# Attention weights split into half-precision parts on their rows and turned by DMA instead of TensorE

### Which function is being tuned?

```python
# x, ctx: (16, 128, 256) f32; mask: (16, 128, 128); 16 heads of 64
q, k, v = heads(layernorm(x) @ WQ.T + bq), heads(ctx @ WK.T + bk), heads(ctx @ WV.T + bv)
scores = where(mask == 0, -32767, q @ k.T / 8)
P = softmax(scores)
x = x + concat(P @ v) @ WO.T + bo
h = layernorm(x)
w, e = top_k(softmax(h @ router), 4);  w = w / sum(w)
out = x + sum over 4 experts of w * (gelu(h @ up[e]) @ down[e])
```

### Which lines change?

P is no longer turned by TensorE. ScalarE rounds the exponentials where they lie, in their rows, to the high half; GpSimd subtracts for the low half; a transposing DMA turns both halves of one batch row (128 x 1024 f16) into `pt`, which has two buffers, the second in an area of the experts' weights that is not yet used. The f32 exponentials have one buffer instead of two, so the masking of a step waits for the split of the step before. TensorE's order changes: the output projection (`wo`) stands behind the projection of K, P V behind it, the logits behind P V. VectorE takes the statistics of the next pair's x a step earlier. The DMAs of a pair are spread over its four steps, and GpSimd's lists are cut into parts.

```diff
-            def p_transpose(i, g, b):
-                dst = open_t(i, g, f"p{b}")
-                pe.wait_ge(exp_done, 8 * (HG * i + g - 1) + 4 * b + 4)
-                for j in range(GH):
-                    last = pe.transpose(dst[:, j * SEQ:(j + 1) * SEQ], probs[:, (g - 1) % 2, b, j, :], ident[:, :])
-                last.then_inc(t_full, 1)
...
+            def turn_probs(i, g):
+                n = HG * i + g
+                for b in range(2):
+                    sp.wait_ge(p_split, 2 * n + b + 1)
...
+                    sp.dma_start_transpose(pt[g % 2][:, b, :, :, :].rearrange("p s h q -> p (s h) q"),
+                                           halves[:, b, :, :, :].rearrange("p s h k -> p (s h k)")).then_inc(p_turned[b], 16)
+
+            def slot(i, g):          # SP
...
+                if g == 1 and real_pair(i, -1) and (not isinstance(i, int) or i + 1 <= EARLY):
+                    load_mat(i + 1)
+                turn_probs(i, g)
+                if g == 0 and real_pair(i, 2):
...
+                    sp.dma_start(x_in[:, :, :], two(x_rows, i + 2)).then_inc(x_loaded, 16)
+                if g == 1 and real_pair(i, -1):
+                    x2_out(i)
+                    sp.dma_start(x_res[:, :, :], two(x_rows, i)).then_inc(res_loaded, 16)
+                if g == 2 and real_pair(i, -1):
                     halves_out(i)
...
             def pv(i, g):            # TensorE
...
-                    pe.wait_ge(t_lo_done, t_use(i, g, f"p{b}") + 1)
+                    pe.wait_ge(p_turned[b], 16 * (HG * i + g))
...
             def slot(i, g):          # TensorE
...
-                if real(i, g - 1):
-                    p_transpose(i, g, 0)
                 if real(i, g + 3):
                     project(HG * i + g + 3, ahead, 0)
-
-                if real(i, g - 1) and not real(i, g + 3):
-                    p_transpose(i, g, 1)
+                if real(i, g + 3):
+                    project(HG * i + g + 3, ahead, 1)
                 if real(i, g - 2):
                     wo(i, g)
-                if real(i, g - 1) and real(i, g + 3):
-                    p_transpose(i, g, 1)
-                if real(i, g + 3):
-                    project(HG * i + g + 3, ahead, 1)
+                if real(i, g - 1):
+                    pv(i, g)
                 if "logits" in bank_uses(i, g):
                     logits(i, g)
-                if real(i, g - 1):
-                    pv(i, g)
+                if "list" in bank_uses(i, g):
+                    lists(i, g, "list")
...
             def probs_high(i, g, b): # ScalarE
...
-                act.activation(pt_hi[:, b, :, :].rearrange("p a b -> p (a b)"), trans_bank[t_bank(i, g, f"p{b}")][:, :],
-                               ACT.Copy).then_inc(t_hi_done, 1)
+                n = HG * i + g
+                if not isinstance(n, int) or n >= 1:
+                    act.wait_ge(p_turned[b], 16 * n)
+                act.wait_ge(exp_done, 8 * n + 4 * b + 4)
+                act.activation(halves[:, b, 0, :, :], probs[:, b, :, :], ACT.Copy).then_inc(p_hi_done, 1)
...
             def mask_scores(i, g, b):  # VectorE
...
+                if not isinstance(i, int) or HG * i + g >= 1:
+                    dve.wait_ge(p_split, 2 * (HG * i + g) + b - 1)
...
             def slot(i, g):          # VectorE
...
-                if real(i, g - 1) and not places:
-                    probs_low(i, g, 0)
-                    probs_low(i, g, 1)
...
+                if g == HG - 1 and real_pair(i, 2):
+                    x_stats(i + 2)
...
+            def probs_low(i, g, b):  # GpSimd
+                pool.wait_ge(p_hi_done, 2 * (HG * i + g) + b + 1)
+                apart(pool)
+                pool.tensor_tensor(halves[:, b, 1, :, :], probs[:, b, :, :], halves[:, b, 0, :, :],
+                                   ALU.subtract).then_inc(p_split, 1)
```

More of the change, by code:

```diff
@@ L77, in made @@
     return not isinstance(i, int) or 0 <= i < EARLY
-SPLIT_USES = ("z", "p0", "p1", "xn")
+SPLIT_USES = ("z", "xn")
 LIST_USES = ("list", "last", "last_ranks")
@@ L88, in bank_uses @@
     if isinstance(i, int) and i == PAIRS:
-        return (["z", "p0", "p1"], ["z"], ["ranks"],
+        return (["z"], ["z"], ["ranks"],
                 ["logits", "last_ranks", "list", "last", "table0", "table1", "table2"])[group]
@@ L93, in bank_uses @@
         uses.append("z")
-    if real(i, group - 1):
-        uses += ["p0", "p1"]
     if group == 3 and real_pair(i, -1):
@@ L192, in xattn_ffn @@
         x2 = sb("x2", [P, 2, D], F32)
-        probs = sb("probs", [P, 2, 2, GH, SEQ], F32)
-        pt = sb("pt", [P, 2, 2, GH, SEQ], F16)
-        pt_hi, pt_lo = pt[:, 0, :, :, :], pt[:, 1, :, :, :]
+        probs_area = sb("probs_area", [P, 2, 2 * GH * SEQ], F32)
+        probs = probs_area[:, 0, :].rearrange("p (b h k) -> p b h k", b=2, h=GH)
+        halves = probs_area[:, 1, :].bitcast(F16).rearrange("p (b s h k) -> p b s h k", b=2, s=2, h=GH)
+        pt_even = sb("pt_even", [P, 2 * 2 * GH * SEQ], F16)
+        pt = [flat.rearrange("p (b s h q) -> p b s h q", b=2, s=2, h=GH)
+              for flat in (pt_even[:, :], e_w[:, SHARED - 1, 0, :])]
         z = sb("z", [P, 2, GH, DK], F32)
@@ L284, in xattn_ffn @@
         table = sb("table", [1, TILES], I32)
-        probs_flat = probs[:, :, :, :, :].rearrange("p s b h k -> p (s b h k)")
+        probs_flat = probs_area[:, :, :].rearrange("p s n -> p (s n)")
         act_f = probs_flat[:, 0:1024].rearrange("p (s n t) -> p s n t", s=2, n=2)
         act_hi = probs_flat[:, 1024:2048].bitcast(F16).rearrange("p (q n t) -> p q n t", q=4, n=2)
-        act_lo = pt[:, :, :, :, :].rearrange("p a b h k -> p (a b h k)").rearrange("p (q n t) -> p q n t", q=4, n=2)
+        act_lo = pt_even[:, :].rearrange("p (q n t) -> p q n t", q=4, n=2)
         xt = moving[:, :, :, :, :].rearrange("p k n c t -> p (k n c t)").rearrange(
@@ L333, in xattn_ffn @@
         exp_done = sem("exp_done")
+        p_hi_done, p_split = sem("p_hi_done"), sem("p_split")
+        p_turned = [sem(f"p_turned{b}") for b in range(2)]
         inv_done = sem("inv_done")
@@ L450, in turn @@
                                        gathered[:, t % 2, 0:subs(t), :].rearrange("p s n -> p (s n)")).then_inc(xt_turned, 16)
-            def trip(i):
-                if real_pair(i, 2):
+            def turn_probs(i, g):
+                n = HG * i + g
+                for b in range(2):
+                    sp.wait_ge(p_split, 2 * n + b + 1)
+                    apart(sp)
+                    if not isinstance(n, int) or n >= 1:
+                        sp.wait_ge(p_turned[b], 16 * n)
+                        apart(sp)
+                    if not isinstance(n, int) or n >= 2:
+                        sp.wait_ge(pv_done, 2 * (n - 2) + b + 1)
+                        apart(sp)
+                    sp.dma_start_transpose(pt[g % 2][:, b, :, :, :].rearrange("p s h q -> p (s h) q"),
+                                           halves[:, b, :, :, :].rearrange("p s h k -> p (s h k)")).then_inc(p_turned[b], 16)
+            def slot(i, g):
+                if g == 0 and real_pair(i, 1) and not (isinstance(i, int) and i == 0):
+                    sp.wait_ge(penalty_ready, i + 1)
+                    apart(sp)
+                    sp.dma_start(mask_in[:, :, :], two(mask_rows, i + 1)).then_inc(mask_loaded, 16)
+                if g == 1 and real_pair(i, 2):
+                    sp.wait_ge(ctx_ready, i + 2)
+                    apart(sp)
+                    sp.dma_start(ctxt[:, :, :], ctx_rows[:, :, bass.ds((i + 2) * TOK, TOK)]).then_inc(ctx_loaded, 16)
+                if g == 1 and real_pair(i, -1) and (not isinstance(i, int) or i + 1 <= EARLY):
+                    load_mat(i + 1)
+                turn_probs(i, g)
+                if g == 0 and real_pair(i, 2):
                     sp.wait_ge(xn_done, 2 * i + 4)
@@ L501, in _ @@
             sp.dma_start(mask_in[:, :, :], mask_rows[:, 2:4, :]).then_inc(mask_loaded, 16)
-            trip(0)
-            with sp.Fori(1, PAIRS - 2) as i:
-                trip(i)
+            for i in range(2):
+                for g in range(HG):
+                    slot(i, g)
+            with sp.Fori(2, PAIRS - 2) as i:
+                for g in range(HG):
+                    slot(i, g)
             for i in range(PAIRS - 2, PAIRS):
-                trip(i)
+                for g in range(HG):
+                    slot(i, g)
             sp.wait_ge(proj_full, 3 * STEPS)
@@ L595, in pv @@
                 for b in range(2):
-                    pe.wait_ge(t_lo_done, t_use(i, g, f"p{b}") + 1)
+                    pe.wait_ge(p_turned[b], 16 * (HG * i + g))
+                    part = pt[(g - 1) % 2]
                     for j in range(GH):
@@ L599, in pv @@
                         v = slice(h * DK, (h + 1) * DK)
-                        last = three(z_bank[:, (GH * b + j) * DK:(GH * b + j + 1) * DK], pt_hi[:, b, j, :],
```

(76 more changed lines are left out.)

30 lines of the change are left out of this document (2 added, 28 removed).

### What does the profiler show before the change?

How to read it: one execution, slowest core, us unless ns; L and a number is a source line. 1 busy time by engine, 2 the same in 40 slices (tenths; PEclk the granted TensorE clock), 3 DMA queues, 4 the chain that set the end, 5 groups by cost and what they waited for, 6 DMA issues and landing times.

```text
span 758.0 us, 21875 instructions
## 1 busy us (share of the span) xinstructions
PE 688.1 (91%) x7117; PEld 600.8 (79%) x7118; DVE 451.2 (60%) x1409; ACT 440.4 (58%) x1141; POOL 334.1 (44%) x359
## 2 busy tenths in 40 slices
PE   4889989899898989776999999999999999999995
PEld 3668878778787878665888888888888888888874
DVE  4768888888878788883568655444443333333322
ACT  4667877777777868562574555455544444444332
POOL 3103134737372928172554455345435544544422
PEclk9999999999999999998999999999999999999999
DMA  8400212131312112022765655466345533543531
GB/s 292 146 16 19 102 46 104 36 111 35 111 35 97 48 55 55 1 57 56 166 133 123 139 88 118 118 139 132 61 70 83 78 62 68 83 74 46 62 57 22
DMA packets 77718, 63.42 MB, mean 84 GB/s; under 512 B 50176, under 2 KB 72448, under 8 KB 75488
## 3 DMA queue, kind: packets, MB, share of 16 engines
q1 hardware_dynamic: 62880, 35.68, 18.4%
q0 software_dynamic: 13632, 18.62, 16.0%
q10 hardware_dynamic: 1152, 8.39, 3.2%
HBM read 37.77 MB, written 13.50 MB: 68 GB/s over the span
## 4 chain that ended last, share of the span: by engine, by line
PE 74%; DVE 11%; ACT 6%; issue 5%; DMA 2%; SPq 0%; DVEq 0%; POOLq 0%; POOL 0%; ACTq 0%
PE bank L523 23%; PE bank L525 22%; PE bank L524 22%; PE bank L563 3%; PE bank L539 2%; ACT probs L915 2%; DVE probs L1133 1%; DVE xn L1166 1%; ACT v_hi L951 1%; DVE zt_lo L1116 1%; PE bank L555 1%; ACT e_w L946 1%; ACT pt L924 1%; PE bank L569 1%; DVE e_w L1148 1%
## 5 line engine op out<-in xcount | busy, mean ns | idle before, releaser
L523 PE MATMUL bank<-moving,e_w 128*128 128x256 f16 (+1 forms) x880 | 234.4, 269 | 15.6 <-issue 5.7
L525 PE MATMUL bank<-moving,e_w 128*128 128x256 f16 (+1 forms) x880 | 234.5, 268 | 0.0
L524 PE MATMUL bank<-moving,e_w 128*128 128x256 f16 (+1 forms) x880 | 233.9, 268 | 0.0
L1494 DVE TENSOR_TENSOR pt<-probs 128x512 f16<-128x512 f32 (+1 forms) x156 | 100.5, 644 | 216.1 <-ACT probs L1063 216.1
L1062 ACT ACTIVATE probs<-bank 128x512 f16<-128x512 f32 (+1 forms) x156 | 87.2, 559 | 212.2 <-PE bank L525 211.2
L1805 POOL DMA_INDIRECT out<-y_rows,place_id x71 | 114.7, 1616 | 182.8 <-DVE y_rows L1503 151.5
L523 PE MATMUL bank<-e_w,probs 128*128 x568 | 155.0, 273 | 0.0
L524 PE MATMUL bank<-e_w,probs 128*128 x568 | 155.0, 273 | 0.0
L525 PE MATMUL bank<-e_w,pt 128*128 x568 | 154.8, 273 | 0.0
L523 PEld LDWEIGHTS bank<-moving,e_w 128*128 (+1 forms) x880 | 86.6, 98 | 31.9 <-issue 20.3
L915 ACT ACTIVATE probs<-probs,low 128x128 f32<-128x128 f32 x256 | 99.2, 391 | 7.3 <-DVE low L1133 7.3
(11 more groups left out here) (218 smaller groups left out, 1320.2 us busy)
## 6 DMA issues: line engine op xcount, KB each, us to landing
stage<-in_expert_w SPq DMA_DIRECT2D x8, 1024.0 KB, 4.9
stage<-in_expert_w ACTq DMA_DIRECT2D x8, 1024.0 KB, 7.4
e_w<-in_attn_w SPq DMA_DIRECT2D x3, 768.0 KB, 8.1
rows_in<-in_x SPq DMA_DIRECT2D x8, 256.0 KB, 4.6
rows_in<-in_ctx_t SPq DMA_DIRECT2D x8, 256.0 KB, 2.7
x_res<-in_x SPq DMA_DIRECT2D x8, 256.0 KB, 2.9
out<-x SPq DMA_DIRECT2D x8, 256.0 KB, 2.2
normed<-x2h SPq DMA_DIRECT2D x8, 256.0 KB, 2.3
```

The source lines that it names most:

```text
L523: pe.matmul(dst, left_hi, right_hi, start=first, stop=False, skip_group_check=check)
L524: pe.matmul(dst, left_hi, right_lo, start=False, stop=False, skip_group_check=check)
L525: return pe.matmul(dst, left_lo, right_hi, start=False, stop=last, skip_group_check=check)
L1494: dve.tensor_tensor(act_lo[:, q, :, 0:width], act_f[:, q % 2, :, 0:width], act_hi[:, q, :, 0:width], ALU.subtract).then_inc(act_ready, 1)
```

### What were the times without the change?

| what | value |
|---|---|
| median of 3 runs | 762.97 us (761.97 to 764.83) |
| the profiled execution | 759.76 us, span 758.0 us |
| TensorE busy, whole span | 688.1 us (91%) |
| VectorE, ScalarE, GpSimd busy | 451.2, 440.4, 334.1 us |
| 200 to 250 us: TensorE, VectorE, ScalarE, GpSimd busy | 45.93, 43.01, 37.33, 25.15 us of 50 |
| 300 to 350 us: TensorE, VectorE, ScalarE, GpSimd busy | 35.16, 37.40, 27.93, 25.10 us of 50 |
| 400 to 760 us: TensorE, VectorE, ScalarE, GpSimd busy | 341.58, 145.97, 163.17, 163.65 us of 360 |

### What happened to the run time?

Faster: a run takes 0.79% less time than it did.

The changed kernel took 755.9 us (median of 7 runs, 754.11 to 759.47) against 762.55 us before (759.87 to 764.83): ratio 0.9921, interval 0.9901 to 0.9942. The gain is 6.7 us.

The account below looks back on a forecast made before the run. TensorE was taken to set the order in the attention stage, busy most of each step. Gains of 28 and 15 us less 20 us lost made 23 us, giving 740 us, range 720 to 767 us.

Parts of the forecast that it names:

- 28 us of TensorE's work: Attention stage: taking out eight transposes of P a step saves TensorE 0.87 us a step, 28 us over 32 steps.
- 15 us of its waits: Attention stage: half of TensorE's 14.7 us of idle waits counted as possible gain, about 15 us over 32 steps.
- 20 us lost to a weight load: The 1 MB weight load before a step's two turns can delay them about 3 us in each of seven pairs.
- room for: GpSimd takes over two subtractions a step, 1.165 us each, 2.3 us a step, which it was said to have room for.
- 12 to 13 us: Estimated time from a step's scores to its turned P, leaving 1 or 2 us before P V of the next step.
- All of it lies on the path: Claim that all 28 us of TensorE's transposes of P, over 32 steps, lie on the path.
- the 43 us: Gain set against the 48 us loss in the slower case: TensorE's 28 us of work and 15 us of waits.
- the forecast's other side: Turned P late by 1.5 us every step, queueing behind DMAs and GpSimd's lists: 48 us lost, about 768 us; slower 0.14.

### Why was the prediction wrong?

The time forecast was 740 us; it came out at 755.9 us, a gain of 6.7 us where about 23 were expected. The sum was 28 us of TensorE's work and 15 us of its waits gained, and 20 us lost to a weight load. Nothing was set down for GpSimd's new work; that step failed, and the three terms did not come out as priced either. That the time lies within the stated 720 to 767 us is not owed to the sum.

**The main cause: the subtraction moved to GpSimd took back 29 us.** With GpSimd's subtraction for the low halves of P cut to 8 columns (the low halves then stay zero) and everything else of the change in place, the kernel took 726.7 us; with it, 755.9. The prediction gave GpSimd's 2.3 us a step no price, since it had "room for" them. The size was right (1.156 us for each of the two a step, 1.165 forecast) and the room was an average over the stage that said nothing of the order. Of the way from a step's scores to its turned P the prediction estimated 12 to 13 us; in the pair from 220.59 us on it was 16.8, 16.3, 15.2 and 13.8 us to the landing of the second turn. From the moment VectorE has written the slots of a pair, from which GpSimd makes the lists of the routing (235.9 us), to the end of its jobs in step 4 (262.9 us), GpSimd was busy 24.7 of 27.0 us after the change. There lists, subtractions of P, the mask and the weights follow each other in one queue. Whether another order in that queue would cost less was not tried. The chain of waits of the changed kernel runs through it (start, duration, what):

```profile
249.71 2.65 POOL e_w L397 x4
252.35 1.13 POOL probs_area L1717
...
253.66 1.23 SPq L467
...
254.99 3.13 DMA x2t<-x2h
...
261.63 1.44 DVE tied L1224
...
266.52 2.26 DVE xn L1173 x2
```

Four comparisons for the lists hold up P's subtraction, behind it wait the turn of P and that of x2 (the tokens after attention, which the routing reads), then the logits and the routing, then x's normalising, and then the slots again, from which the next lists start. It is a loop around the pair, and a link made shorter can run into the next hindrance. Issuing x2's turn earlier shortened step 4 by 1.05 us and lengthened step 1 by 0.8, where an operation of the routing now stood still against GpSimd's subtraction of weights, 2.10 instead of 0.29 us; the kernel stayed at 756.4 us. Giving P's signal ahead of the full subtraction gave 760.5 us. The single buffer of the exponentials cost little: the masking waited 0.6 us for it between 140 and 300 us.

**A third of it is VectorE standing still.** With each subtraction replaced by writes of the same length on GpSimd (1.13 us) that read nothing, the kernel took 745.7 us, 10 us less, and VectorE's `place` and `gate`, two operations of the routing, and the residual fell from 1.05, 0.63 and 1.15 us to 0.18, 0.16 and 0.69. The other 19 us come with the 1.13 us itself: on P's way, in GpSimd's queue, and in where its later jobs meet VectorE's. The runs don't separate these. The Trainium skill states on its page "SBUF — State Buffer", section "Who interferes with whom", that a VectorE instruction with two SBUF inputs contends with a GpSimd instruction that reads SBUF, and not with one that only writes it. The trace agrees, with 1.05 against 0.18 us for `place`; operations that read PSUM didn't change (the masking 284 ns before and 285 after, z 692 and 692).

**A part of the loss came with the normalising of x in its new place.** VectorE takes the statistics of x a step earlier. Now normalising follows right behind GpSimd's reciprocal root, when GpSimd begins a subtraction of weights (2.13 us); it went from 0.64 to 1.08 us a half in the mean. Before and after, 140 to 300 us:

```profile
L1166 DVE TENSOR_SCALAR xn<-rows_in,mv,rs 128x256 f32<-128x256 f32 x8 | 4.8, 641 | 0.0
...
L1173 DVE TENSOR_SCALAR xn<-rows_in,mv,rs 128x256 f32<-128x256 f32 x8 | 8.3, 1078 | 0.0
```

With two waits on GpSimd that let VectorE go first, normalising took 0.41 us and the kernel 748.0 us, 8 us less than the changed kernel. The same waits freed `place` (0.18 us), so the 8 us belong to both, and no run moved the statistics back by themselves.

**The 15 us of waits were not gained.** The prediction took half of TensorE's waits as gain. Those before the output projection and before x's transpose did shrink, from 5.4 to 3.9 and from 4.5 to 2.6 us in 150 us, and the one before P's transposes went with them. New ones took their place, 6.4 us for V, 3.5 for Q and 8.4 for the turned P and x2, and all waits together grew from 14.7 to 24.8 us.

**"All of it lies on the path" failed for TensorE's 28 us.** With six of the eight transposes a step out of the kernel before, the time stayed (ratio 0.9993). Steps 2 to 4 of a pair became 0.32 us shorter each, and step 1 longer, 12.93 instead of 12.18 us, with VectorE busy 12.14 us of it instead of 10.85: two of its operations, no more work than before, stood still 1.4 us longer against GpSimd's subtractions of weights. In the pair read, VectorE lost there what TensorE gave. Shrinking VectorE's subtraction in the kernel before brought 6 us. The changed kernel with GpSimd's subtraction shrunk, which has neither work, was 35.6 us faster than the kernel before. That is near the 43 us that the prediction had as gross gain, but it holds the work of both engines and the new order, which no run separates, and a price for TensorE's work alone was no measure of it.

**The weight load before the turns, priced at 20 us, was not the cost.** The load does push the turn behind it: with GpSimd's subtraction shrunk, that turn landed 6.5 us after its issue instead of 3.0, the 3 us that were forecast, but among TensorE's waits of 140 to 300 us none for a turned P is left. In the changed kernel it landed after 4.1 us, and the waits for a turned P (5.4 us in those 160 us, about 0.35 us a step, where the forecast's other side had 1.5) ended with turns that went out right behind GpSimd's subtraction: one subtraction ended at 245.13 us, its turn went out at 245.38 and landed at 248.45, and TensorE went on at 248.50.

**No choice of engine was free.** With the low halves by VectorE, on its rows, the kernel took 748.0 us; with the lists' rows moved to VectorE instead, 763.0 us. VectorE was the cheaper place for the low halves, by 8 us.

### What carries over to other kernels?

Before work goes to an engine with a low busy share, read its queue in the stretch where the new work must run: what stands ahead of it, who waits for what stands behind it, and what ends last there. Between VectorE and GpSimd, look as well for operations on SBUF that will overlap, since VectorE's can stand still until GpSimd's ends. In a loop over several engines, price a removal by leaving that work out in a trial, not by its busy time: here two removals were worth 0 and 6 us by themselves in the old order, and a kernel with neither work, in the new order, was 36 us faster.

### What did the runs show of the hardware that was not expected?

- A VectorE operation of 16 elements a row (`place`) took 1.05 us instead of 0.18 us, ending within 0.03 us of the end of a GpSimd subtraction that had started 0.14 us ahead of it. One of 128 elements (`lead`) took 2.1 us instead of 0.29 us against GpSimd's subtraction of weights, 2.17 us.
- An operation of VectorE with one input tensor in SBUF stood still as well: of the two halves of normalising x, the first took 1.65 to 2.02 us, to about the end of GpSimd's subtraction of weights, and the second 0.40; both took 0.41 us where GpSimd waited.
- GpSimd was held up too: with the low halves on VectorE, its comparisons took 1.01 and 1.10 us beside VectorE's subtraction instead of 0.60, and that subtraction 0.63 to 0.70 us, no longer than by itself.
- On GpSimd, writing 128x512 f16 without reading took 0.56 to 0.57 us, half of the subtraction's 1.16 us.
- In the kernel with six of eight transposes out, TensorE's granted clock fell to 1.2 GHz for 3.4 us in step 1 of some pairs, after a wait of 2.4 us; two pairs with the same wait kept the full 2.4 GHz. Those with the drop were 40.6 us long against 40.0 us of these, so it does not explain why nothing was won. With the lists' rows on VectorE the third to the seventh pair all had such a drop, and what it cost there isn't separated.
